# Twenty-four further TensorE matmuls after the last output bank of a split-fp32 contraction

### What is the reference?

```python
outer = x0[:, :, None] * x[:, None, :]            # x0, x: (2048, 128)
out = jnp.einsum('bfp,ofp->bo', outer, W) + b     # W: (256, 128, 128)
return out[:, :, None]
```

### What was edited?

Behind the last part TensorE gets two waits that concern copies of earlier parts (three by ScalarE, two by VectorE), and then 24 more matmuls into banks of `acc` that have been copied out already; nobody reads what they write. The first four read every fourth column of `zh` as moving data (512 columns, 16 bytes apart). The next four read 512 adjacent columns of `zh` in interleaved order: the even columns, then the odd ones (8 bytes apart). After a drain of TensorE come sixteen matmuls that use a quarter of the rows each (32 of 128 partitions, 128 outputs, 512 columns), in four rounds of four; the four of a round lie in the four row quarters of the array and write four different banks. The output is not changed by any of them.

```diff
+QUARTER = P // 4
...
                 done.then_inc(part_done, 1)
 
+            pe.wait_ge(act_part_copied, 3)
+            pe.wait_ge(dve_part_copied, 2)
+            for i in range(4):
+                nc.tensor.matmul(acc[:, 0, cols(i % 3)], wh[:, 0, i, 0:P],
+                                 zh[:, i, :].rearrange("k (c s) -> k s c", s=4)[:, 0, :], start=True, stop=True)
+            for i in range(4):
+                nc.tensor.matmul(acc[:, 0, cols(i % 3)].rearrange("o (s c) -> o s c", s=2), wh[:, 0, i, 0:P],
+                                 zh[:, i, cols(0)].rearrange("k (c s) -> k s c", s=2), start=True, stop=True)
+            pe.drain()
+
+            def quarter(q, i):
+                rows = slice(q * QUARTER, (q + 1) * QUARTER)
+                h, n = divmod(q, 2)
+                return nc.tensor.matmul(acc[:, h, cols(n)], wh[rows, 0, i, 0:P], zh[rows, i, cols(n)],
+                                        start=True, stop=True, tile_position=(q * QUARTER, 0))
+
+            for i in range(4):
+                for q in range(4):
+                    quarter(q, i)
```

### What does the profiler show before the change?

How to read it: one execution, slowest core, us unless ns; L and a number is a source line. 1 busy time by engine, 2 the same in 40 slices (tenths; PEclk the granted TensorE clock), 3 DMA queues, 4 the chain that set the end, 5 groups by cost and what they waited for, 6 DMA issues and landing times.

```text
span 706.0 us, 7725 instructions
## 1 busy us (share of the span) xinstructions
PE 701.3 (99%) x3087; PEld 577.7 (82%) x3087; DVE 610.7 (87%) x316; ACT 281.5 (40%) x178; POOL 0.2 (0%) x4
## 2 busy tenths in 40 slices
PE   9999999999999999999999999999999999999998
PEld 5888888888888888888888888888888888888886
DVE  7999999988888888888988889888898888888851
ACT  4444444334433343344334433443334334433431
POOL 0000000000000000000000000000000000000000
PEclk9999999999999999999999999999999999999999
DMA  9920202020020200202002010020100211000003
GB/s 350 364 91 30 91 29 68 23 89 30 30 89 0 89 30 30 89 0 89 30 30 89 19 70 30 30 89 30 59 30 30 89 30 59 30 30 0 1 1 119
DMA packets 11816, 44.16 MB, mean 63 GB/s; under 512 B 1440, under 2 KB 1696, under 8 KB 9888
## 3 DMA queue, kind: packets, MB, share of 16 engines
q1 hardware_dynamic: 10800, 42.34, 17.0%
q10 hardware_dynamic: 1008, 1.70, 0.7%
HBM read 41.94 MB, written 2.10 MB: 62 GB/s over the span
## 4 chain that ended last, share of the span: by engine, by line
PE 99%; DMA 1%; ACT 0%; SPq 0%; issue 0%
PE acc L417 96%; PE acc L503 2%; DMA w_raw<-w_first 1%; ACT x_rot L287 0%; SPq L150 0%
## 5 line engine op out<-in xcount | busy, mean ns | idle before, releaser
L228 ACT CAST zh<-z 128x2048 fp32r<-128x2048 f32 x120 | 230.0, 1916 | 381.6 <-PE acc L417 348.7
L307 DVE TENSOR_TENSOR zl<-z,zh 128x2048 fp32r<-128x2048 f32 x120 | 274.8, 2290 | 72.5 <-ACT zh L228 72.5
L299 DVE TENSOR_TENSOR z<-x_rot 128x2048 f32<-128x2048 f32 x120 | 274.2, 2285 | 0.0
L417 PE MATMUL acc<-zh,wh 128*128 128x512 f32 x996 | 267.1, 389 | 0.0
L417 PE MATMUL acc<-zh,wl 128*128 128x512 f32 x996 | 266.7, 389 | 0.0
L417 PE MATMUL acc<-zl,wh 128*128 128x512 f32 x996 | 247.5, 389 | 0.0
L417 PEld LDWEIGHTS acc<-zh,wh 128*128 128x128 f32 x996 | 186.8, 188 | 39.3 <-issue 0.4
L417 PEld LDWEIGHTS acc<-zh,wl 128*128 128x128 f32 x996 | 187.1, 188 | 38.8
L417 PEld LDWEIGHTS acc<-zl,wh 128*128 128x128 f32 x996 | 187.0, 188 | 38.8
L334 DVE TENSOR_TENSOR wl<-w_raw,wh 128x1024 fp32r<-128x1024 f32 (+1 forms) x34 | 39.3, 1156 | 0.0
L219 ACT CAST wh<-w_raw 128x1024 fp32r<-128x1024 f32 (+1 forms) x34 | 33.9, 996 | 2.4 <-DMA w_raw<-w_first 2.4
(11 more groups left out here) (9 smaller groups left out, 11.9 us busy)
## 6 DMA issues: line engine op xcount, KB each, us to landing
x_rot<-x_rows SPq DMA_DIRECT2D x15, 1024.0 KB, 4.8
w_raw<-w_pieces SPq DMA_DIRECT2D x30, 512.0 KB, 3.3
x_rot<-x_halves SPq DMA_DIRECT2D x13, 512.0 KB, 11.9
x_rot<-x_quarters SPq DMA_DIRECT2D x8, 256.0 KB, 5.1
w_raw<-w_first SPq DMA_DIRECT2D x4, 256.0 KB, 5.7
out_t<-x_rot ACTq DMA_DIRECT2D x4, 256.0 KB, 2.5
out_t<-x_rot SPq DMA_DIRECT2D x3, 256.0 KB, 2.5
x_rot<-x_quarters ACTq DMA_DIRECT2D x2, 256.0 KB, 4.0
```

What stands on the lines that cost most here:

```text
L228: nc.scalar.copy(zh[:, j % RING, :], z[:, j % RING, :]).then_inc(zh_ready, 1)
L299: nc.vector.tensor_tensor(z[:, j % RING, :], x0_rot[:, slot, :], x_rot[:, j, :], ALU.mult).then_inc(z_ready, 1)
L307: nc.vector.tensor_tensor(zl[:, j % RING, :], z[:, j % RING, :], zh[:, j % RING, :].bitcast(f32), ALU.subtract).then_inc(zl_ready, 1)
L417: return nc.tensor.matmul(acc[:, h, cols(n)], wj, zz[:, j % RING, cols(n)], start=start, stop=stop)
```

### How fast was the old version?

| what | value |
|---|---|
| time, median of 3 runs | 708.15 us (708.07 to 708.35) |
| profiled execution, its own time | 707.83 us |
| span of that execution in the trace | 706.0 us |
| PE (TensorE matmul) busy | 701.3 us, 99%, 3087 matmuls |
| PEld (TensorE weight load) busy | 577.7 us, 82% |
| DVE (VectorE) busy | 610.7 us, 87% |
| ACT (ScalarE) busy | 281.5 us, 40% |
| granted TensorE clock over the span | 1.0 |

### Did it help?

Run time stayed within half a per cent, up by 0.34%.

| what | before | after |
|---|---|---|
| time, median | 708.16 us (708.01 to 708.39, 7 runs) | 710.3 us (710.11 to 712.4, 7 runs) |
| ratio after to before | | 1.0034 (95% interval 1.0024 to 1.0044; of the medians alone 1.0030) |
| profiled execution, its own time | 707.83 us | 710.53 us |
| span in the trace | 706.0 us | 708.7 us |

What follows compares the result with a forecast made beforehand. TensorE's added stream beyond the 3 us tail sets the end: from 702.80 us, 1.84 + 0.92 + 0.35 + 1.92 + 0.27 us reach 708.1 us, 2.1 us behind the old end, giving 710.25 us. Expected 710.2 us, 708.3 to 712.2.

Steps and rivals of the forecast that it cites:

- the first 3 us are free, and what lies beyond sets the end: Behind the last output matmul: TensorE idles 3 us during the last copy and store; only added work beyond that costs time.
- The waits on earlier copies cost nothing: Ahead of the added matmuls: the copies waited for lie far back, so the first new matmul starts at 702.80 us.
- a stride of four columns halves the pace: First four added matmuls: assumed double the full matmul's cost, 1.84 us for the four, with no row showing such a read.
- the interleaved four at the full pace: Second four added matmuls: each costs 0.23 us like a full matmul of 512 columns, 0.92 us for the four.
- the quarters held back by their weight loads: Sixteen matmuls after the drain: they overlap, but weight loads follow one another 0.12 us apart, 1.92 us, with remainder 0.27.
- Drain and remainder: Between strided matmuls and quarters: the drain exposes a matmul's remainder (0.39 less 0.23) and a weight load (0.19), 0.35 us.
- The strongest way to the other side: Quarters: four of a round run at once, 0.23 us a round, saving 1.0 us: 709.25 us; no chance given.

### Why was the prediction right, and where two of its terms were wrong?

The main cause: the added matmuls keep TensorE busy for longer than the tail that used to end the kernel. Before, the last copy and store ended the span 3.32 us after the start of the last output matmul; now TensorE's own stream ends it after 5.44 us, 2.12 us more (708.16 to 710.3 us by the medians). Of those 2.12 us, 1.78 us come from strided reading: with the same eight matmuls reading adjacent columns the span ended 3.66 us after that start, and the kernel took 708.6 us beside 708.34 for the kernel before.

| run | start of last output matmul to end of span, us | more than before, us |
|---|---|---|
| before | 3.32 | |
| changed | 5.44 | 2.12 |
| quarters alone (the sixteen matmuls of 32 rows), no strided matmuls | 3.32 | 0.00 |
| adjacent columns in place of strided | 3.66 | 0.34 |
| pairs of columns with gaps of two, and two runs of 256 with a gap, in place of strided | 4.60 | 1.28 |
| all quarters in one row quarter | 9.39, some 1.2 of it by a fallen clock | 6.07 |

**Right: the first 3 us are free, and what lies beyond sets the end.** With the strided matmuls left out, TensorE's stream ended 1.59 us after the start of the last output matmul, and the kernel took as long as before (ratio 1.0001, 0.9991 to 1.0011). With adjacent columns in place of the strided ones it ended 3.43 us after that start, and the span 0.23 us later. The waits on earlier copies cost nothing: the first strided matmul starts 0.12 us after the last output matmul, at the pace of those ahead of it.

**Right, by a guess: a stride of four columns halves the pace.** The prediction assumed 1.84 us for four of them without a row to rest on; the chain of waits of the changed kernel shows 1.84, and from the first of them to the start of the next group there are 1.82. The granted clock was full (1.00) over this stretch, so the slow pace is not a clock at half.

**Wrong: the interleaved four at the full pace.** The prediction counted them as ordinary full matmuls, 0.92 us for the four; they took 1.80 to 1.82. Reading columns 8 bytes apart is as slow as reading them 16 bytes apart, 0.45 us for 512 columns instead of 0.23. The Trainium skill, "SBUF — State Buffer", in the note on cachelines, asks for two accesses to a line of 16 bytes for full bandwidth. The interleaved read makes two to each and still ran at half pace, as did the read of adjacent pairs (1.81 us for four); here the measurement decides against that bound.

**Wrong: the quarters held back by their weight loads.** The prediction gave sixteen loads 0.12 us each, 1.92 us with 0.27 of remainder, 2.19 in all; they took 1.21. The timeline of the changed kernel, read up to four later and later moments, shows them come in fours; the last line is that of their sixteen weight loads:

```profile
707.27 0.50 PE L533 MATMUL acc<-zh,wh 32*128 32x512 f32 x4
...
707.27 0.74 PE L533 MATMUL acc<-zh,wh 32*128 32x512 f32 x8
...
707.27 0.97 PE L533 MATMUL acc<-zh,wh 32*128 32x512 f32 x12
...
707.27 1.21 PE L533 MATMUL acc<-zh,wh 32*128 32x512 f32 x16
...
707.26 0.77 PEld L533 LDWEIGHTS acc<-zh,wh 32*128 32x128 f32 x16 [0.94 <-issue]
```

Behind the first, a round of four costs 0.23 to 0.24 us, the pace of one whole matmul, loads included: sixteen loads of 0.18 us each were done within 0.77 us, so loads overlap too. With all sixteen put into one row quarter a single one cost 0.23 us at the full clock, as much as a round of four here, so it is the different rows that let them overlap. (Those sixteen took 5.15 us in all, some 1.2 of it because the granted clock fell to half under the last of them.) The pace of 0.12 us had been read from matmuls of 256 columns: it showed how far apart their loads came, not how close loads can come. The Trainium skill, "TensorE: Matmul & The Clock Gate", Part 3, says that matmuls in distinct row groups run concurrently; this trace agrees, with 0.23 us for the four of a round.

**Why the total was right all the same.** The interleaved four cost 0.9 us more than the sum held, and the quarters about 1.0 us less. Drain and remainder were put at 0.35 us and took 0.25 (705.20 + 1.82 = 707.02 us to 707.27): the weight load of 0.19 us that the prediction counted there shows in part, and behind that point: the profile lets the first quarter start 0.01 us after the start of its load, and the first four last 0.50 us together where a single one lasts 0.39. The 0.22 us from TensorE's end to the end of the span were not in the sum. These four errors nearly cancel, so the agreement of 710.25 us forecast with 710.3 measured does not bear out the single terms.

**The strongest way to the other side** had rounds of four at the pace of one matmul, with 709.25 us. That mechanism is what happened; it did not bring the time down because the interleaved reads took back as much.

### What carries over to other kernels?

Work that only has to be done by the end is free in an engine's idle tail, up to the moment at which the last store would have landed; measure that tail from the engine's last needed instruction (3.3 us here, where the span also ran 0.2 us beyond TensorE's end when that came last) and compare it with the added stream. For fp32r matmuls lay out the moving data so that a matmul's columns are adjacent, or come in long adjacent runs; and put matmuls of 32 rows into the four row quarters in turn, with four different banks as targets as here (one bank for several of them was not tried). When a sum of several guessed terms meets the measured time, check the terms one by one before any of them is used again. Before a slow pace is put down to an instruction, read the granted clock of its stretch.

### What was not expected of the hardware?

- Strides of two and of four columns, and pairs out of four, all cost the same 0.45 us for 512 fp32r columns; a stride of four is no slower than one of two. Two runs of 256 columns with a gap cost 0.23 us. Where between 2 and 256 adjacent columns the full pace returns was not tried.
- A matmul of 32 rows and 512 columns costs 0.23 us at the full granted clock, as one of 128 rows does, with new weights each time; four of them in the four row quarters cost the same 0.23 us together.
- With all sixteen in one row quarter the granted clock fell from 1.00 to 0.50 some 2.4 us after the first of them; from the strided matmuls up to then TensorE had no shown gap above 0.1 us. Their pace went from 0.23 to 0.43 us. The cause is open.
